# Message stage of a graph-network kernel: shared PSUM banks for sums and transposes, six banks for products, and another order of loads and stores

### Which function is being tuned?

```python
# 3125 nodes x 256, 50000 edges sorted by dst, all float32
def L0(x, src, dst, w, K, b):                    # neighbour stage
    return relu(segment_sum(w[:, None] * x[dst_of_pair], src_of_pair) @ K + b)
x = layernorm(x + L0(...))                       # "head" stage: relu, residual, norm
def L1(h, src, dst, ea, eW1, eb1, eW2, eb2, nW1, nb1, nW2, nb2, gamma, beta):
    m   = relu(concat([h[src], h[dst], ea]) @ eW1 + eb1) @ eW2 + eb2   # message stage
    agg = segment_sum(m, dst, n_nodes)
    upd = relu(concat([h, agg]) @ nW1 + nb1) @ nW2 + nb2               # update stage
    return layer_norm(h + upd) * gamma + beta
x = layernorm(x + L1(...))
```

### Which lines change?

It does four things. The ring `idx` of row numbers is six groups long in place of three. In the head, `sync` issues the loads of five chunks before the first store and each later chunk one part of blocks sooner, and the edge weights and the first edge tiles are loaded in the middle of the stores. In the message stage an octet's transposes are written into the bank that held its sums, so that the bank's next sums wait for the adds, and the two banks that this frees go to products, which are made five tiles ahead, and not three. ScalarE prepares windows eight tiles ahead, and not six.

```diff
-    LEAD = 6
+    IQ = 6
+    LEAD = 8
+    PB = 6
-                idx = sb(st, "idx_q", [P, 12], I32)
+                idx = sb(st, "idx_q", [P, 4 * IQ], I32)
 # indices(k), VectorE
-                            r, s, t = k % 2, 4 * (k % 3), ND + 4 * k
+                            r, s, t = k % 2, 4 * (k % IQ), ND + 4 * k
-                            if k >= 3:
+                            if k >= IQ:
                                 for j in range(4):
-                                    dve.wait_ge(q_add[s + j], 16 * (k // 3))
+                                    dve.wait_ge(q_add[4 * (k % 3) + j], 16 * ((k - IQ) // 3 + 1))
 # banks
-                ps_p = pb(st, "ps_p_m" + tag, [P, 4, HID])
-                ps_a = pb(st, "ps_a_m" + tag, [P, 2, HID])
-                ps_t = pb(st, "ps_t_m" + tag, [P, 2, HID])
+                ps_p = pb(st, "ps_p_m" + tag, [P, PB, HID])
+                ps_s = pb(st, "ps_s_m" + tag, [P, 2, HID])
 # sync, head
-                            chunk(0)
-                            chunk(1)
-                            chunk(2)
-                            edge_weights()
-                            for k in range(NQ):
-                                if k < ND_Q:
-                                    dst_rows(k)
-                                features(k)
+                            for c in range(5):
+                                chunk(c)
                             for i, (z, b) in enumerate(ab_ops):
                                 c = part_of[b]
-                                if z == "A" and b == parts[c][0] and 1 <= c < NPC - 2:
-                                    chunk(c + 2)
+                                if z == "A" and b == parts[c][0] and 2 <= c < NPC - 3:
+                                    chunk(c + 3)
+                                if z == "B" and b == 2:
+                                    edge_weights()
+                                    for k in range(NQ):
+                                        if k < ND_Q:
+                                            dst_rows(k)
+                                        features(k)
                                 sp.wait_ge(n_ev, i + 1)
 # prod(t), TensorE
-                            if t >= 4:
-                                pe.wait_ge(m_join, t - 3)
+                            if t >= PB:
+                                pe.wait_ge(m_join, t - PB + 1)
 # sums(o, r), TensorE
                             if r == 0 and o >= 2:
-                                pe.wait_ge(m_ev, o - 1)
+                                pe.wait_ge(m_add, 4 * (o - 1))
 # turns(o), TensorE
                             pe.wait_ge(m_ev, o + 1)
-                            if o >= 2:
-                                pe.wait_ge(m_add, 4 * (o - 1))
-                        for t in range(3):
+                        for t in range(PB - 1):
                             prod(t)
                         for s in range(n_tiles + 8):
-                            if s + 3 < n_tiles:
-                                prod(s + 3)
+                            if s + PB - 1 < n_tiles:
+                                prod(s + PB - 1)
```

More of the change, by code:

```diff
@@ L827, in _ @@
                                 pool.wait_ge(s_tables[table_of[i]], 16)
-                            pool.indirect_dma_start(table[table_of[i]][:, :], bass.IndirectOffsetOnAxis(ap=idx[:, s:s + 1], axis=0),
+                            pool.indirect_dma_start(table[table_of[i]][:, :], bass.IndirectOffsetOnAxis(ap=idx[:, i % (4 * IQ):i % (4 * IQ) + 1], axis=0),
                                                     msg[:, s, :], None, compute_op=ALU.add).then_inc(q_add[s], 16)
@@ L1279, in join @@
                             dve.wait_ge(m_gat[t % NGAT], 16 * (t // NGAT) + 16)
-                            dve.tensor_tensor(gat(t), ps_p[:, t % 4, :], gat(t), ALU.add).then_inc(m_join, 1)
+                            dve.tensor_tensor(gat(t), ps_p[:, t % PB, :], gat(t), ALU.add).then_inc(m_join, 1)
                         at = {}
@@ L1297, in add @@
                             cols = sumT[:, :, bass.ds(at.pop(k), SW)]
-                            dve.tensor_tensor(cols, ps_t[:, o % 2, :].rearrange("p (q n) -> p q n", n=P)[:, :, j * SW:(j + 1) * SW],
+                            dve.tensor_tensor(cols, ps_s[:, o % 2, :].rearrange("p (q n) -> p q n", n=P)[:, :, j * SW:(j + 1) * SW],
                                               cols, ALU.add).then_inc(m_add, 1)
@@ L1328, in transposed @@
                             act.wait_ge(n_t, b + 1)
-                            act.copy(aggd[:, b, :], ps_t[:, b % 2, 0:2 * P]).then_inc(n_tc, 1)
+                            act.copy(aggd[:, b, :], ps_s[:, b % 2, 0:2 * P]).then_inc(n_tc, 1)
                         def evacuated(i):
@@ L1334, in evacuated @@
                                 act.wait_ge(n_st[i % NR], 16 * (i // NR))
-                            act.copy(ring[:, i % NR, :], ps_p[:, i % 4, :]).then_inc(n_ev, 1)
+                            act.copy(ring[:, i % NR, :], ps_p[:, i % PB, :]).then_inc(n_ev, 1)
                         if first_pass:
@@ L1371, in evac @@
                                 act.wait_ge(m_tr, o)
-                            act.copy(sst[:, :], ps_a[:, o % 2, :]).then_inc(m_ev, 1)
+                            act.copy(sst[:, :], ps_s[:, o % 2, :]).then_inc(m_ev, 1)
                         for b in range(NS):
@@ L1394, in transposes @@
                             for c in range(2):
-                                mm = pe.transpose(ps_t[:, b % 2, c * P:(c + 1) * P], h[:, b, c * P:(c + 1) * P], ident[:, :])
+                                mm = pe.transpose(ps_s[:, b % 2, c * P:(c + 1) * P], h[:, b, c * P:(c + 1) * P], ident[:, :])
                             mm.then_inc(n_t, 1)
@@ L1401, in heads @@
                                 pe.wait_ge(n_tc, b + 1)
-                            if i >= 4:
-                                pe.wait_ge(n_ev, i - 3)
+                            if i >= PB:
+                                pe.wait_ge(n_ev, i - PB + 1)
                             for c in range(2):
-                                mm = pe.matmul(ps_p[:, i % 4, :], aggd[:, b, c * P:(c + 1) * P], (wa if z == "A" else wb)[:, c, :],
+                                mm = pe.matmul(ps_p[:, i % PB, :], aggd[:, b, c * P:(c + 1) * P], (wa if z == "A" else wb)[:, c, :],
                                                start=c == 0, stop=c == 1)
@@ L1426, in prod @@
                                 pe.wait_ge(m_pick, sum_tiles[b][-1] + 1)
-                            if t >= 4:
-                                pe.wait_ge(m_join, t - 3)
-                            pe.matmul(ps_p[:, t % 4, :], lhs[0:SW + EA + 1, t % (4 * NQ), :], rhs[0:SW + EA + 1, b % 8, :],
+                            if t >= PB:
+                                pe.wait_ge(m_join, t - PB + 1)
+                            pe.matmul(ps_p[:, t % PB, :], lhs[0:SW + EA + 1, t % (4 * NQ), :], rhs[0:SW + EA + 1, b % 8, :],
                                       start=True, stop=True).then_inc(m_prod, 1)
@@ L1439, in sums @@
                             for j, t in enumerate(ts):
-                                pe.matmul(ps_a[j * SW:(j + 1) * SW, o % 2, :], hot[:, t % (4 * NQ), :], gat(t),
+                                pe.matmul(ps_s[j * SW:(j + 1) * SW, o % 2, :], hot[:, t % (4 * NQ), :], gat(t),
                                           start=r == 0, stop=r == len(sum_tiles[4 * o]) - 1).then_inc(m_sum, 1)
@@ L1444, in turns @@
                             pe.wait_ge(m_ev, o + 1)
-                            if o >= 2:
-                                pe.wait_ge(m_add, 4 * (o - 1))
                             for q in range(4):
-                                mm = pe.transpose(ps_t[:, o % 2, q * P:(q + 1) * P], sst[:, q * P:(q + 1) * P], ident[:, :])
+                                mm = pe.transpose(ps_s[:, o % 2, q * P:(q + 1) * P], sst[:, q * P:(q + 1) * P], ident[:, :])
                             mm.then_inc(m_tr, 1)
-                        for t in range(3):
+                        for t in range(PB - 1):
                             prod(t)
                         for s in range(n_tiles + 8):
-                            if s + 3 < n_tiles:
-                                prod(s + 3)
+                            if s + PB - 1 < n_tiles:
+                                prod(s + PB - 1)
                             for o, r in sums_at.get(s, []):
```

### Where does the old version spend its time?

The page is one execution under the profiler, slowest core; times in us unless marked ns, Lnnn a source line. Parts: engine busy times, 40 slices in busy tenths (PEclk is TensorE's granted clock), DMA queues, the critical chain, the costliest instruction groups (busy, mean ns, idle before and its releaser), DMA issues. The chain is left out here.

```text
span 1417.9 us, 21487 instructions
## 1 busy us (share of the span) xinstructions
PE 1156.3 (82%) x4757; PEld 520.1 (37%) x4757; DVE 778.4 (55%) x2205; ACT 676.7 (48%) x1668; POOL 766.5 (54%) x649
## 2 busy tenths in 40 slices
PE   5476778777989144797999999999989899699996
PEld 4343433333666112333222222222233333255554
DVE  7498889887433224411555555555556466323344
ACT  2355554444333022344667776777778688211000
POOL 0288888878887200014677777777766564203222
PEclk9788798789999676898999999999999899899998
DMA  9677877768776554437788888888999787001000
GB/s 343 235 119 122 134 125 123 115 100 127 119 118 98 135 174 145 163 134 244 223 259 252 250 252 265 263 263 262 261 275 271 224 266 227 22 15 37 25 15 32
DMA packets 134058, 242.17 MB, mean 171 GB/s; under 512 B 23492, under 2 KB 72005, under 8 KB 133148
## 3 DMA queue, kind: packets, MB, share of 16 engines
q0 software_dynamic: 62512, 136.01, 41.4%
q1 hardware_dynamic: 70444, 94.28, 22.0%
q10 hardware_dynamic: 960, 10.35, 1.8%
HBM read 184.00 MB, written 56.56 MB: 170 GB/s over the span
## 5 line engine op out<-in xcount | busy, mean ns | idle before, releaser
L1429 PE MATMUL ps_p_ma<-rhs_ma,lhs_ma 97*128 97x512 f32 x784 | 406.0, 627 | 40.6 <-DVE gatA L1280 18.0
L1207 POOL DMA_INDIRECT gatA<-A_scratch,sci x324 | 310.1, 957 | 200.0 <-PE ps_a_ma L1440 84.2
L828 POOL DMA_INDIRECT table_scratch<-msg_q,idx_q x204 | 329.7, 1616 | 90.7 <-issue 55.8
L1366 ACT ACTIVATE gatA<-gatA 128x512 f32<-128x512 f32 x324 | 200.3, 618 | 125.8 <-DVE gatA L1280 125.8
L1280 DVE TENSOR_TENSOR gatA<-ps_p_ma,gatA 128x512 f32<-128x512 f32 x324 | 214.7, 681 | 59.9 <-PE ps_p_ma L1429 59.7
L1429 PEld LDWEIGHTS ps_p_ma<-rhs_ma,lhs_ma 97*128 97x128 f32 x784 | 122.3, 191 | 279.1 <-issue 180.5
L748 PE MATMUL ps_k_d<-kr_d,lw_d 128*128 128x250 f32 (+3 forms) x376 | 154.3, 527 | 66.2 <-DVE M L606 41.8
L1298 DVE TENSOR_TENSOR M<-ps_t_ma,M 128x128 f32 x264 | 75.2, 285 | 135.3 <-PE ps_t_ma L1448 131.0
L1356 ACT ACTIVATE lhs_ma<-drow_ma,nwin 32x128 f32<-32x128 int32 (+1 forms) x264 | 116.0, 439 | 9.0 <-DMA drow_ma<-in_dst_row 8.9
L748 PEld LDWEIGHTS ps_k_d<-kr_d,lw_d 128*128 128x128 f32 x376 | 71.5, 223 | 123.3 <-issue 66.3
L1440 PE MATMUL ps_a_ma<-gatA,hot_ma 128*32 128x512 f32 x648 | 101.3, 607 | 3.0 <-ACT gatA L1366 3.0
(11 more groups left out here) (154 smaller groups left out, 1523.3 us busy)
## 6 DMA issues: line engine op xcount, KB each, us to landing
rhs_ma<-B_scratch SPq DMA_DIRECT2D x264, 64.0 KB
srow_q<-in_src_row SPq DMA_DIRECT2D x51, 256.0 KB
lhs_ma<-in_eaT SPq DMA_DIRECT2D x98, 128.0 KB, 4.2
table_scratch<-M ACTq DMA_DIRECT2D x3, 3328.0 KB, 16.2
win_q<-xk_scratch SPq DMA_DIRECT2D x204, 32.0 KB
A_scratch<-wts SPq DMA_DIRECT2D x25, 256.0 KB, 2.0
B_scratch<-wts SPq DMA_DIRECT2D x25, 256.0 KB, 4.5
drow_ma<-in_dst_row SPq DMA_DIRECT2D x98, 64.0 KB
```

Of the source, the lines that this page charges most:

```text
L828: pool.indirect_dma_start(table[table_of[i]][:, :], bass.IndirectOffsetOnAxis(ap=idx[:, s:s + 1], axis=0), msg[:, s, :], None, compute_op= ...
L1207: pool.indirect_dma_start(gat(t), None, A_d[:, :], bass.IndirectOffsetOnAxis(ap=sci[:, t:t + 1], axis=0)).then_inc(m_gat[t % NGAT], 16)
L1366: act.activation(gat(t), gat(t), ACT.Relu).then_inc(m_relu, 1)
L1429: pe.matmul(ps_p[:, t % 4, :], lhs[0:SW + EA + 1, t % (4 * NQ), :], rhs[0:SW + EA + 1, b % 8, :], start=True, stop=True).then_inc(m_prod, 1)
```

### What were the times without the change?

| | |
|---|---|
| median of 3 runs | 1422.27 us (1420.61 to 1426.5) |
| the profiled execution, its own time | 1419.72 us |
| its span in the profile | 1417.9 us |
| TensorE busy | 1156.3 us (82%) |
| VectorE busy | 778.4 us (55%) |
| ScalarE busy | 676.7 us (48%) |
| GpSimd busy | 766.5 us (54%) |
| DMA queue of indirect transfers | 62512 packets, 136.01 MB, 41.4% of 16 engines' span |
| hardware DMA queue q1 | 70444 packets, 94.28 MB, 22.0% |

### Faster or slower?

New time over old: 0.9654, so faster.

The changed kernel takes 1372.42 us (median of 4 runs, 1369.03 to 1375.27), the kernel before 1421.44 us beside it: a ratio of 0.9654 (95% interval 0.9613 to 0.9695), so 49 us less. The profiled executions differ by 44.5 us (spans 1417.9 and 1373.4 us).

What follows compares the result with a forecast made beforehand. Nearly all the effect was expected in the head, where TensorE starves because loads are issued behind stores in one in-order queue. 1422 - 36 (head) - 1 (message stage) - 2 (index ring) = 1383 us, 8 times in 10 between 1370 and 1402.

Steps and rivals of the forecast that it cites:

- the terms for the head: Head: chunk loads issued as soon as a buffer is free keep TensorE fed; 36 us off.
- the index ring: Neighbour stage: longer ring takes 25.5 us of waits from VectorE, but GpSimd's indirect adds set the end; 2 us off.
- the rate of a fed TensorE: Head: 250 TensorE records at 46 in 20 us at full clock, so 109 us.
- a cold clock: Head: a few us allowed for cold clock before counting 36 us off.
- the old end: Head: it would end near 607 us and not near 647 us, from a first block near 498 us.
- the 15 that were forecast: Head: TensorE's waits for normalized blocks after the first shrink from 54 us to perhaps 15.
- the DMA engines had room: Head: loads are late from issue behind stores, not from full DMA engines, whose share is about half.
- The message stage: Message stage: TensorE already 97% busy, and its join waits of 7.1 us in 300 are not removed; 1 us off.
- the shared bank's wait had steps to spare: Message stage: the shared bank's wait for adds comes with steps to spare.
- The strongest way to the other side: Head gains nothing through mutual hold-ups and a full result ring; 66 octets lose 0.3 us each: 1442 us; slower given 0.03.

### Why was the prediction right, and where its terms were off?

The forecast was 1383 us in a range of 1370 to 1402 us, against 1421.44 us before; 1372.42 us were measured, 2.4 us inside the fast end of the range. The direction, the stage and the mechanism were right; the terms for the head and the index ring were both too small, 36 us where 43 us were measured and 2 us where 6 us were.

- **The main cause: chunk loads no longer wait behind stores in the in-order queue of `sync`, so TensorE is fed in the head.** The forecast counted 36 us for it. With the head's order of loads and stores alone changed the kernel took 1377.32 us, 43 us less (ratio 0.9697, 0.9658 to 0.9735), and the stretch from the head's first to its last product took 112.3 us in place of 153.1 us, in that run and in the whole change alike. In the kernel before a chunk buffer was free at 497.1 us and its load was issued at 522.8 us, behind a store whose product TensorE could make only after the chunk before it had landed. With the two extra product banks alone the head was unchanged (152.8 us).
- **The size of that term.** The forecast worked from the rate of a fed TensorE, 250 records at 46 in 20 us, so 109 us, and the fed head took 112.3 us. It took a few us off for a cold clock, and the 3.3 us above 109 us are about that. It is the old end that the term had wrong: put at 647 us, it was 651.4 us. So the head lost 40.8 us in the traces and not 36. The waits for blocks after the first went from 54.4 to 21.4 us, not to the 15 that were forecast, so 33.0 us went there; the 200 products also got cheaper, 93.3 us busy and not 100.0 us, as the granted clock from 520 to 560 us was 1.00 and not 0.80. A starved TensorE also ran slower.
- **That the DMA engines had room.** The forecast read this from their share of about half. It held, with less room to spare than half: from 480 to 520 us the share rose from 0.60 to 0.89, and VectorE's waits for loads still fell from 66.0 to 18.8 us. With the later chunks' loads on ScalarE's queue, and stores and edge loads in their old order, the kernel was still 23 us faster (1398.36 us), so loads and stores could run side by side. The Trainium skill, "Perfetto Trace Analysis", section "DMA Optimizations", says that it may make sense to give inputs one issuing engine and outputs another. By that run, in which four of the seven chunks moved, it is a gain, though a smaller one than the better order on one queue (23 and 43 us); ScalarE's own work stood still while it issued, for 6.8 us with one chunk.
- **The edge loads.** The forecast spoke only of stores in front of the loads. The edge loads (22 small loads of edge weights and first edge tiles, issued behind chunk 2) were the second obstacle: with the chunk loads ahead of the stores and the edge loads left at their old place the kernel took 1390.41 us and the stretch 119.3 us, and moving the edge loads alone was worth nothing that can be measured (ratio 0.9979, 0.9953 to 1.0005). The two together (43 us) give more than the sum of each alone (29 and at most a few us).
- **The message stage, forecast at 1 us off.** The reason given holds: a product five tiles ahead with six banks waits for the same join as one three ahead with four, and TensorE's waits for joins from 700 to 1000 us were 6.8 us with it and 7.1 us before. With this part alone the ratio was 1.0012 (0.9988 to 1.0035). That the shared bank's wait had steps to spare was too generous in the octets of four tiles, where the sums waited 6.2 us in four waits (8.0 us in six waits in the whole change). Whether this costs a few us in the end is open: the stretch was 567.6 and 568.5 us in the two traces with the new banks, and 560.2 to 566.6 us in six with the old, but the times don't part them.
- **The index ring, forecast at 2 us off, was the term whose reason failed.** The forecast said that a longer ring spares VectorE 25.5 us of waits that are not on the path. With it alone the kernel took 6.0 us less (2.7 to 9.2). That GpSimd's indirect adds set the end of the stage is right, but the forecast took all of GpSimd's idle time for issue. The waits of the kernel before also list 25.5 us for ScalarE's message copies, 12 waits, of which one of 13.8 us was left with the long ring. VectorE's wait for a ring slot was thus in part on the path: the run shows that removing it brought the messages in time and the last add forward by 5.3 us, while the link between the two, late one-hots, is read from the code.
- **The strongest way to the other side, 1442 us,** had the head gain nothing for contention and each octet lose 0.3 us. The head gained, and the sums' waits for the shared bank came to 8.0 us in all, and not to the 20 us of that case.

The parts add up: 43 us for the head's order and 6 us for the ring, less the 2 us by which the message part alone was slower (within its interval), is 47 us, beside 49 us measured for all; the difference is within the intervals.

### What carries over to other kernels?

In a queue that issues in order, compare the time at which a load's buffer comes free with the time at which the load is issued (here 497.1 and 522.8 us). The queue's total wait at its stores isn't the sign by itself: it was 122.7 us before, and still 113.3 us in the run that moved the loads to another queue and gained 23 us. A load whose buffer is free but that stands behind a store of a result not yet made turns a pipeline into alternation. Put loads that depend only on free buffers ahead, and also keep bulk issue (here 22 small loads of weights and first edge tiles, 12 us of issue) out of their way. Look too at what the consumer asks for first: here chunk c could be normalized only once chunk c + 1 had been added up, so a late load held back the chunk before it too. Whether computing the shift ahead of that add would help was not tried. A deeper ring or more banks pay only where the slot is what ended the wait; a product made further ahead that waits for the same join pays nothing. And an engine's wait can be on the path though another engine sets the end: follow the last engine's remaining idle time back to who feeds it.

### What did the runs show that was not expected?

The issue of a load is not a constant cost. For most chunks the three table loads took the queue 1.4 to 1.7 us together, and chunk 1's did so too directly behind those of chunk 0 (1.46 us in every trace on `sync`). But those of chunk 0, the first of the stage, took 2.0 to 2.9 us, and those of chunk 4 (five blocks) took 4.81 us directly behind chunk 3's on `sync` (edge loads at their old place) and 3.84 us on ScalarE's queue, where chunk 3 was still under way. The load of `x` that follows took 1.64 and 2.88 us there, in place of about 0.5 us for chunks 0 to 3. On an engine that also computes, this stops its work: ScalarE was issuing for 6.8 us before it normalized its second block. The cause of the longer issues is open; they were seen beside large loads under way, and no run took it apart.
